# Linear attention in a vision tower: 128 patches as one block of keys and values, class tokens apart

### What is the reference?

```python
b, n, c = x.shape                       # 16, 129, 192 (x is layer-normed)
qkv = jnp.einsum('bnc,dc->bnd', x, qkv_w).reshape(b, n, 3, H, E)
q, k, v = qkv[:, :, 0], qkv[:, :, 1], qkv[:, :, 2]
q_ = jax.nn.relu(q) + SCALE
k_ = jax.nn.relu(k) + SCALE
kv = jnp.einsum('bnhe,bnhd->bhed', k_, v)
k_sum = jnp.sum(k_, axis=1)
z = 1.0 / (jnp.einsum('bnhe,bhe->bnh', q_, k_sum) + EPS)
out = jnp.einsum('bnhe,bhed->bnhd', q_, kv) * z[..., None]
return jnp.einsum('bnc,dc->bnd', out.reshape(b, n, c), proj_w) + proj_b
```

### Which lines change?

Keys and values of an item are made from its 128 patches alone, in one block of 128 partitions; the two PSUM banks now hold two items instead of two chunks. The class tokens of all 16 items are projected once, ahead of the loop, into 16 partitions of the output's bank. Their keys are multiplied by an identity, spread over 16 items, into cls_k_own, in which item b's slice holds only row b. Each key sum adds a second product, cls_k_own's slice with all class values. The buffers behind it are filled by GpSimd, and the identity comes by a DMA beside the weights.

```diff
--- before.py
+++ after.py
@@ -500,8 +500,12 @@
         mask = st.sb("mask", [HALF, 2, HALF])
         eps = st.sb("eps", [HALF, 1])
         q = st.sb("q", [HALF, 2, 2, N])
-        k = st.sb("k", [65, 2, 2, D])
-        v1 = st.sb("v1", [65, 2, 2, 2, HALF + 1])
+        k = st.sb("k", [PATCHES, 2, D])
+        v1 = st.sb("v1", [PATCHES, 2, 2, HALF + 1])
+        ident = st.sb("ident", [ITEMS, ITEMS])
+        cls_k = st.sb("cls_k", [ITEMS, D])
+        cls_k_own = st.sb("cls_k_own", [PATCHES, ITEMS, D])
+        cls_v1 = st.sb("cls_v1", [PATCHES, 2, HALF + 1])
         kv = st.sb("kv", [HALF, 2, 2, HALF])
         key_sum = st.sb("key_sum", [HALF, 2, 2, HALF])
         den = st.sb("den", [HALF, 2, N])
@@ -514,15 +518,19 @@
             sp.dma_start(w_proj[:], dram["linattn_proj"]).then_inc(loaded, 16)
             sp.dma_start(b_proj[:], dram["linattn_cols"]).then_inc(loaded, 16)
             sp.dma_start(mask[:], dram["head_mask"]).then_inc(loaded, 16)
+            sp.dma_start(ident[:], dram["ident"][0:ITEMS, 0:ITEMS]).then_inc(loaded, 16)
 
         layer_norm(nc, dram, h, xn, "linattn_norm", loads)
-        k_v_ps = st.ps("k_v_ps", [65, 2, 512])
+        k_v_ps = st.ps("k_v_ps", [PATCHES, 2, 512])
         kv_bank = st.ps("kv_ps", [HALF, 512])
         banks = {name: st.ps(name, [HALF, 512]) for name in ("q_ps", "num_ps", "den_ps", "o_ps")}
         q_ps, num_ps, den_ps, o_ps = (banks[name][:, 0:2 * N].rearrange("p (j n) -> p j n", j=2)
                                       for name in ("q_ps", "num_ps", "den_ps", "o_ps"))
+        o_bank = banks["o_ps"]
         kv_ps = kv_bank[:, 0:2 * (HALF + 1)].rearrange("p (j f) -> p j f", j=2)
-        names = ("ones_ready k_v_done q_done v_ready k_ready q_ready kv_done kv_ready den_done num_done den_ready "
+        cls_k_v_ps = o_bank[0:ITEMS, 0:2 * D]
+        xn_items = xn[:].rearrange("p j (b n) -> p j b n", n=N)
+        names = ("ones_ready cls_blank cls_done cls_v_ready cls_k_ready cls_own_ready k_v_done q_done v_ready k_ready q_ready kv_done kv_ready den_done num_done den_ready "
                  "rden_ready heads_ready proj_done h_ready").split()
         sem = {n: st.sem(n) for n in names}
 
@@ -533,22 +541,28 @@
             @block.gpsimd
             def _(pool):
                 pool.memset(eps[:], 1e-6).then_inc(sem["ones_ready"], 1)
-                pool.memset(v1[:, :, :, :, HALF:], 1.0).then_inc(sem["ones_ready"], 1)
+                pool.memset(v1[:, :, :, HALF:], 1.0).then_inc(sem["ones_ready"], 1)
+                pool.memset(cls_v1[:], 1.0).then_inc(sem["cls_blank"], 1)
+                pool.memset(cls_k_own[:], 0.0).then_inc(sem["cls_blank"], 1)
 
             @block.tensor
             def _(pe):
-                pe.wait_ge(loaded, 64)
+                pe.wait_ge(loaded, 80)
                 pe.wait_ge(sem["ones_ready"], 2)
 
                 def project_k_v(b):
-                    if b:
-                        pe.wait_ge(sem["k_ready"], b)
-                        pe.wait_ge(sem["v_ready"], b)
-                    for c, (c0, n) in enumerate(QCUT):
-                        for j in range(2):
-                            mm = pe.matmul(k_v_ps[:, c, 0:2 * D], xn[:, j, b * N + c0:b * N + c0 + n],
-                                           w_qkv[:, j, D:3 * D], start=(j == 0), stop=(j == 1))
+                    if b >= 2:
+                        pe.wait_ge(sem["k_ready"], b - 1)
+                    for j in range(2):
+                        mm = pe.matmul(k_v_ps[:, b % 2, 0:2 * D], xn[:, j, b * N + 1:(b + 1) * N],
+                                       w_qkv[:, j, D:3 * D], start=(j == 0), stop=(j == 1))
                     mm.then_inc(sem["k_v_done"], 1)
+
+                def project_class_k_v():
+                    for j in range(2):
+                        mm = pe.matmul(cls_k_v_ps, xn_items[:, j, :, 0], w_qkv[:, j, D:3 * D],
+                                       start=(j == 0), stop=(j == 1))
+                    mm.then_inc(sem["cls_done"], 1)
 
                 def project_q(b):
                     if b:
@@ -565,9 +579,9 @@
                     if b:
                         pe.wait_ge(sem["kv_ready"], 2 * b)
                     for j in range(2):
-                        for c, n in enumerate(KEYS):
-                            mm = pe.matmul(kv_ps[:, j, :], k[0:n, b % 2, c, j * HALF:(j + 1) * HALF],
-                                           v1[0:n, b % 2, c, j], start=(c == 0), stop=(c == 1))
+                        half = slice(j * HALF, (j + 1) * HALF)
+                        pe.matmul(kv_ps[:, j, :], k[:, b % 2, half], v1[:, b % 2, j], start=True, stop=False)
+                        mm = pe.matmul(kv_ps[:, j, :], cls_k_own[:, b, half], cls_v1[:, j], start=False, stop=True)
                     mm.then_inc(sem["kv_done"], 1)
 
                 def attend(b):
@@ -589,16 +603,21 @@
                     pe.wait_ge(sem["heads_ready"], b + 1)
                     if b:
                         pe.wait_ge(sem["h_ready"], 2 * b)
+                    else:
+                        pe.wait_ge(sem["cls_k_ready"], 1)
                     for m in range(2):
                         for j in range(2):
                             mm = pe.matmul(o_ps[:, m, :], w_proj[:, j, m * HALF:(m + 1) * HALF], heads[:, j, :],
                                            start=(j == 0), stop=(j == 1))
                     mm.then_inc(sem["proj_done"], 1)
 
+                project_class_k_v()
                 project_k_v(0)
                 project_q(0)
+                project_k_v(1)
+                pe.wait_ge(sem["cls_v_ready"], 1)
+                pe.wait_ge(sem["cls_own_ready"], 1)
                 sum_keys(0)
-                project_k_v(1)
                 project_q(1)
                 attend(0)
                 for b in range(ITEMS):
@@ -620,9 +639,8 @@
                     act.wait_ge(sem["k_v_done"], b + 1)
                     if b >= 2:
                         act.wait_ge(sem["kv_done"], b - 1)
-                    act.activation(v1[:, b % 2, :, :, 0:HALF],
-                                   k_v_ps[:, :, D:2 * D].rearrange("p c (j f) -> p c j f", j=2),
-                                   ACT.Copy).then_inc(sem["v_ready"], 1)
+                    act.activation(v1[:, b % 2, :, 0:HALF],
+                                   k_v_ps[:, b % 2, D:2 * D].rearrange("p (j f) -> p j f", j=2), ACT.Copy).then_inc(sem["v_ready"], 1)
 
                 def denominators(b):
                     act.wait_ge(sem["den_done"], b + 1)
@@ -630,6 +648,10 @@
                         act.wait_ge(sem["rden_ready"], b)
                     act.activation(den[:], den_ps, ACT.Identity, bias=eps[:]).then_inc(sem["den_ready"], 1)
 
+                act.wait_ge(sem["cls_blank"], 1)
+                act.wait_ge(sem["cls_done"], 1)
+                act.activation(cls_v1[0:ITEMS, :, 0:HALF], cls_k_v_ps[:, D:2 * D].rearrange("p (j f) -> p j f", j=2),
+                               ACT.Copy).then_inc(sem["cls_v_ready"], 1)
                 copy_values(0)
                 copy_values(1)
                 for b in range(ITEMS):
@@ -639,14 +661,14 @@
 
             @block.vector
             def _(dve):
-                dve.wait_ge(loaded, 64)
+                dve.wait_ge(loaded, 80)
 
                 def read_k(b):
                     dve.wait_ge(sem["k_v_done"], b + 1)
                     dve.wait_ge(sem["v_ready"], b + 1)
                     if b >= 2:
                         dve.wait_ge(sem["kv_done"], b - 1)
-                    dve.tensor_scalar(k[:, b % 2], k_v_ps[:, :, 0:D], 0.0, SCALE, ALU.max,
+                    dve.tensor_scalar(k[:, b % 2], k_v_ps[:, b % 2, 0:D], 0.0, SCALE, ALU.max,
                                       ALU.add).then_inc(sem["k_ready"], 1)
 
                 def read_q(b):
@@ -679,7 +701,15 @@
                         dve.scalar_tensor_tensor(out=tile, in0=o_ps[:, m, :], scalar=b_proj[:, 0, m:m + 1], in1=tile,
                                                  op0=ALU.add, op1=ALU.add).then_inc(sem["h_ready"], 1)
 
+                dve.wait_ge(sem["cls_v_ready"], 1)
+                dve.tensor_scalar(cls_k[:], cls_k_v_ps[:, 0:D], 0.0, SCALE, ALU.max,
+                                  ALU.add).then_inc(sem["cls_k_ready"], 1)
                 read_k(0)
+                dve.wait_ge(sem["cls_blank"], 2)
+                dve.wait_ge(sem["cls_k_ready"], 1)
+                dve.tensor_tensor(cls_k_own[0:ITEMS], cls_k[:].unsqueeze(1).broadcast_to([ITEMS, ITEMS, D]),
+                                  ident[:].unsqueeze(2).broadcast_to([ITEMS, ITEMS, D]),
+                                  ALU.mult).then_inc(sem["cls_own_ready"], 1)
                 read_q(0)
                 mask_heads(0)
                 read_k(1)
```

### What did one profiled run look like?

How to read it: one execution, slowest core, us unless ns; L and a number is a source line. 1 busy time by engine, 2 the same in 40 slices (tenths; PEclk the granted TensorE clock), 3 DMA queues, 4 the chain that set the end, 5 groups by cost and what they waited for, 6 DMA issues and landing times. The chain is left out here.

```text
span 2570.0 us, 32435 instructions
## 1 busy us (share of the span) xinstructions
PE 2131.3 (83%) x10456; PEld 1529.1 (60%) x10456; DVE 1474.4 (57%) x2450; ACT 1049.4 (41%) x2353; POOL 1166.1 (45%) x918
## 2 busy tenths in 40 slices
PE   7897619957999999999877689889996999935996
PEld 5565317735556555565535468745674657725995
DVE  6466404444999999999995645451244236651222
ACT  3213103316888888888863433221121113411221
POOL 1200455541898988989974320031143135423221
PEclk9696759956999999999997579879895979957997
DMA  7003123350111111111110000040122000061112
GB/s 275 11 1 83 45 74 104 103 144 34 39 45 51 50 51 42 43 51 50 51 33 26 1 12 2 16 110 12 35 75 66 1 1 1 1 172 61 37 37 82
DMA packets 74280, 136.71 MB, mean 53 GB/s; under 512 B 13817, under 2 KB 61064, under 8 KB 69189
## 3 DMA queue, kind: packets, MB, share of 16 engines
q1 hardware_dynamic: 60038, 109.12, 14.2%
q0 software_dynamic: 14080, 25.53, 2.9%
HBM read 91.36 MB, written 46.28 MB: 54 GB/s over the span
## 5 line engine op out<-in xcount | busy, mean ns | idle before, releaser
L1969 POOL TENSOR_TENSOR mamba_seen<-mamba_state,mamba_c_all 128x774 f32<-128x774 f32 x256 | 440.9, 1740 | 84.9 <-DVE mamba_state L2266 81.3
L2266 DVE TENSOR_TENSOR_SCAN mamba_state<-mamba_decay,mamba_inject_ps 128x774 f32<-128x774 f32 x256 | 450.0, 1758 | 1.9 <-ACT mamba_decay L2175 1.9
L2049 PE MATMUL mamba_y_ps<-mamba_seen,bimamba_ident 128*128 128x387 f32 x1024 | 376.2, 489 | 1.7 <-POOL mamba_seen L1969 1.5
L2175 ACT ACTIVATE mamba_decay<-mamba_dt,mamba_A 128x256 f32<-128x256 f32 x768 | 329.6, 499 | 10.6 <-DVE mamba_state L2266 9.0
L2252 DVE TENSOR_TENSOR mamba_inject_ps<-mamba_dtu,mamba_b_ps 128x774 f32<-128x774 f32 x256 | 248.1, 969 | 22.7 <-PE mamba_b_ps L2035 13.5
L2049 PEld LDWEIGHTS mamba_y_ps<-mamba_seen,bimamba_ident 128*128 128x128 f32 x1024 | 176.5, 192 | 86.6 <-POOL mamba_seen L1969 4.2
L2964 POOL TENSOR_TENSOR collab_keys<-collab_k_all,collab_mixing 108x1548 f32<-108x1548 f32 (+1 forms) x32 | 89.8, 2827 | 142.6 <-POOLq L67 83.9
L2035 PE MATMUL mamba_b_ps<-mamba_parts,bimamba_sel 128*128 128x258 bf16 x256 | 72.0, 281 | 61.7 <-DVE mamba_inject_ps L2252 58.2
L1509 POOL DMA_INDIRECT geluexp_z<-geluexp_mlp_sent_rows,geluexp_mlp_rows x40 | 53.0, 1326 | 151.7 <-DVE geluexp_mlp_sent_rows L1606 147.3
L1534 PE MATMUL geluexp_mlp_hid_ps<-geluexp_mlp_xt,geluexp_mlp_held 96*128 96x128 f32 x960 | 116.3, 279 | 0.0
L1534 PEld LDWEIGHTS geluexp_mlp_hid_ps<-geluexp_mlp_xt,geluexp_mlp_held 96*128 96x128 f32 x960 | 115.0, 196 | 0.0
(11 more groups left out here) (698 smaller groups left out, 4836.1 us busy)
## 6 DMA issues: line engine op xcount, KB each, us to landing
mamba_c_all<-mamba_c SPq DMA_DIRECT2D x32, 1032.0 KB, 5.5
grouped_xs<-embed_empty SPq DMA_DIRECT2D x1, 7760.0 KB, 27.5
grouped_mlp_rows<-grouped_xs SPq DMA_DIRECT2D x20, 388.0 KB, 3.3
grouped_x_tok<-grouped_z SPq DMA_DIRECT2D x16, 384.0 KB, 6.3
geluexp_up<-in_geluexp_up SPq DMA_DIRECT2D x1, 4608.0 KB, 26.7
geluexp_down<-in_geluexp_down SPq DMA_DIRECT2D x1, 4608.0 KB, 37.2
shared_xs<-embed_empty SPq DMA_DIRECT2D x1, 3880.0 KB, 34.7
geluexp_xs<-embed_empty SPq DMA_DIRECT2D x1, 3880.0 KB, 41.2
```

The costliest lines, as they stand in the source:

```text
L1969: pool.tensor_tensor(seen[:, s % SEEN_BUFS].rearrange("p (c n) -> p c n", c=IC), state[:, s % STATE_BUFS].rearrange("p (c n) -> p c n", c=IC),
L2049: mm = pe.matmul(y_ps[:, i, 0:PART], ident[:], seen[:, s % SEEN_BUFS, i * PART:(i + 1) * PART], start=False, stop=(n == STATES - 1))
L2175: ins = act.activation(decay[:, buf, c, :, a:b], by_item(dt[:, t % 2])[:, c, :, a:b], ACT.Exp, scale=A[:, back(t), c, n:n + 1])
L2266: dve.tensor_tensor_scan(flat[0], flat[1], flat[2], 0.0, ALU.mult, ALU.add).then_inc(sem["scanned"], 1)
```

### What were the times without the change?

| | |
|---|---|
| median of 3 runs | 2570.25 us (2565.87 to 2571.46) |
| span of the profiled execution (its own time, first to last instruction) | 2570.0 us |
| TensorE busy, whole span | 2131.3 us (83%) |
| VectorE busy | 1474.4 us (57%) |
| ScalarE busy | 1049.4 us (41%) |
| GpSimd busy | 1166.1 us (45%) |
| key-and-value matmuls, first and last start | 104.8 and 204.9 us |
| output projection matmuls, first and last start | 121.9 and 218.6 us |

### What was expected?

TensorE was taken to bound the stretch where the change acts; 15 x 1.33 = 20 us gained by the projection, less 3 us at the start, made 17 us less: 2553 us, range 2547 to 2560.

### Faster or slower?

Change in run time: -0.97%.

| | before | after |
|---|---|---|
| median | 2568.1 us (4 runs, 2565.87 to 2571.46) | 2544.22 us (4 runs, 2537.71 to 2547.39) |
| ratio after to before | | 0.9903, 95% interval 0.9887 to 0.9919 |
| span of the profiled execution | 2570.0 us | 2545.7 us |
| linear attention, first matmul to first matmul of the router behind it | 104.83 to 224.53: 119.7 us | 103.36 to 194.68: 91.3 us |
| period of one item | 6.58 us | 4.62 us |

By the ratio the kernel became 24.9 us faster (0.0097 x 2568), 20.8 to 29.0 us by the interval; the two medians lie 23.9 us apart. The stage itself became 28.4 us shorter.

The account below looks back on a forecast made before the run.

Parts of the forecast that it names:

- Who bounds the stage: Linear attention's steady stretch: TensorE, busy all 26.00 us of 26, stays the bound; VectorE, 17.23 us, falls a little.
- The projection's gain: Key-and-value projection per item: four matmul records instead of eight in 2.67 us, so about 1.33 us less.
- The key sum "should leave its length as it is": Key sum per item: still four matmuls, more partitions but the same columns streamed, so no change in length.
- The start: Ahead of the first key sum: masked product, waits for class copies and longer lower-clock stretch cost 3 us more.
- The stretch at the lower clock: At the stage's start: the stretch at granted clock 0.79 becomes longer, part of the 3 us.
- The masked product: Ahead of the first key sum: 3072 elements, at most 3.9 us, partly hidden by queries and item 1's projection.
- The sum: Whole change: 20 us gained by items 1 to 15, less 3 us at the start, gives 17 us less.
- The way to a slower kernel: Wait before first key sum halves the clock for the stage: 14 items at 10.5 us, about 2625 us; slower: chance 0.03.

### Why was the prediction right in its direction and wrong in its size?

The prediction was 2553 us with a range of 2547 to 2560; the kernel took 2544.22 us (ratio 0.9903, interval 0.9887 to 0.9919).

**What caused the outcome.** The linear attention became 28.4 us shorter in the trace, by two gains of the same change on TensorE, which bounds the stage's steady loop. An item took 6.58 us there before and 4.62 us after. The larger gain is the projection of keys and values, four records per item in place of eight: 1.29 us per item. The smaller is the key sum, 0.67 us per item. Its eight matmul records per item stayed eight, but before, matmuls over 64 rows and over 65 rows alternated, and now all run over 128. In the kernel before, 65 rows in every key-sum matmul (the token that lies in both chunks counted twice) took 0.67 us of 6.58 us from each item; in the kernel after, 64 rows in the class product (the key sum's second product, which adds the class token) put 0.67 us back, and 65 rows there put nothing back. Over 13 periods of the loop the kernel before took 85.5 us, the new projection with the class product over 64 rows 68.8 us, and the kernel after 60.1 us.

**Who bounds the stage: right.** The prediction said that TensorE stays the bound and that VectorE still keeps up. TensorE was busy all 26 us of a steady 26 us after the change, and VectorE finished its output addition 0.34 us before the next reciprocal began. Per item VectorE's work fell, as forecast, from some 4.4 us (17.23 x 6.58 / 26) to 3.9 us (21.80 x 4.62 / 26). The loop's end is another matter: from the fourteenth output projection to the fifteenth every kernel took 4.30 us, with the old key sum and with the new one.

**The projection's gain: right.** It was put at 1.33 us per item, half of the 2.67 us up to the key sum. Measured: 1.29 us, from four records 0.322 us apart that fell away. Of the 2.67 us, 0.09 us belonged to the key sum's late start.

**The key sum "should leave its length as it is": this step failed.** The forecast put the key sum's gain at nothing; it measured 0.67 us per item. The argument was that rows do not matter where the streamed columns stay the same. That held between 65 and 128 rows, which ran alike, and not for 64 rows among others. The argument looked at each matmul alone and did not ask why the old key sum took 1.26 us for eight matmul records of 97 columns, 0.157 us each, while the neighbouring query records with 129 columns took 0.11 us. A shorter stream that takes longer was the sign of a cost outside the streaming, and the trace of the kernel before held it.

**The start: the right sign, put too high.** The class tokens' block was to cost 3 us, beyond what item 0's shorter projection pays for. From the stage's first matmul to its first output projection the kernel after took 15.2 us and the kernel before 17.1 us. The projection gains of items 1 and 2 (2.6 us) and the key-sum gains of items 0 and 1 (1.2 us) lie in that stretch, so the block cost some 1.9 us. The stretch at the lower clock did become longer: from 107 to 113 us the granted clock was 0.63, and 0.76 before. The masked product itself took 3.3 us, estimated at most 3.9 us.

**The sum.** The stage was forecast to lose 20 - 3 = 17 us and lost 28.4: some 19.3 us by the projection (15 items) and 9.9 us by the key sum (15 items), less 1.9 us at the start, and 1.1 us more at the stage's end, whose cause stays open. So the key sum is 9.9 of the 11.4 us that were missing. The forecast missed the median by only 8.8 us: it set out from 2570.25 us, the median of three runs, where four gave 2568.1, and the medians fell by 23.9 us where the traced stage lost 28.4. That the 8.8 us lie near the key sum's gain is chance.

**The way to a slower kernel** was that the wait ahead of the first key sum drops the clock for the rest of the stage. In the kernel after, the granted clock was 0.63 from 107 to 113 us and 1.00 from 113 us on through the steady loop; it did not happen. With the class product over 64 rows it was 0.72 from 113 to 119 us in the one traced execution, and 1.00 behind that.

In the one profiled execution the rest of the program gave back some 4 us of the 28.4 (the span fell by 24.3 us): group attention, whose code is the same, had a granted clock of 0.92 in its first 43 us, where the execution before had 1.00, and took 171.6 us where it took 167.5 before. With the class product over 65 rows the linear attention was as long (91.4 us), the group attention took 167.2 us and the span was 2536.9 us; so this give-back came with one execution and not with the change.

### What carries over to other kernels?

When a row of matmuls starts further apart than its neighbours although it streams fewer columns, ask what sets the spacing before taking the length as given. Here it was matmuls over 64 rows between ones over 65 and more; padding the small one by a single row, of zeros if need be, costs nothing in the stream and takes the changes away, and where sizes must differ, grouping them lowers their number, here from four per item to two. Compare starts of records: their durations overlap and hide this.

### What did the runs show of the hardware?

A change between matmuls over 64 rows and over 65 or more cost some 0.166 us at a clock of 1.00: 0.09 us at the change (0.175 us from start to start where 0.085 is usual) and 0.076 us at the next spacing (0.161 us). With four changes per item (64 and 65 rows in turns) the eight key-sum records took the stream 0.67 us longer than with none (65 rows throughout), and with two changes (the 64-row ones first) 0.33 us longer. Between 65, 96 and 128 rows no change cost anything. The Trainium skill, page TensorEngine Tiling (Array Packing), section Tiling Modes, states that "Changing tiling mode (not just tile) drains the TensorE", and its section Performance Considerations names 2x row tiling for a contraction of 64. The traces fit that, at 0.166 us for a change between 64 rows and more; that the tiling mode changed there, no record shows.

The unchanged group attention pays much the same, in the kernel before too. Its product over 49 rows stands between ones over 96 rows; in the timeline its four records of 129 columns take 0.58 us (1541.51 to 1542.09), where four of 0.110 us would take 0.44, and the eight records behind them 0.96 us (1542.09 to 1543.05), where eight like them take 0.88 us in the linear attention.

```profile
1541.51 0.65 PE L2699 MATMUL groupattn_group_ps<-groupattn_gwt 49*65 49x129 f32 x4
1542.09 1.12 PE L2726 MATMUL groupattn_o_ps<-groupattn_heads,groupattn_w_proj 96*96 96x129 f32 x8
1543.05 0.32 PE L2666 MATMUL groupattn_v_ps<-groupattn_w_qkv,xn 96*65 96x192 f32 x1
```

The weight loads themselves were not longer. In the kernel with the class product over 64 rows, the answer for the key sum's tile gives (ns min/median/max, first and last start):

```profile
L583 PEld LDWEIGHTS linattn_kv_ps<-linattn_v,linattn_k x64: 159/163/166, 112.1 to 191.8; 128*96 128x96 f32 x64
...
L584 PEld LDWEIGHTS linattn_kv_ps<-linattn_cls_v,linattn_cls_k_own x64: 156/158/159, 112.5 to 192.1; 64*96 64x96 f32 x64
```

0.163 us for 128 rows and 0.158 us for 64, both with 96 columns. The Trainium skill, page TensorE: Matmul & The Clock Gate, section LDWEIGHTS (loading the stationary operand), says that a load's time goes by its columns and not by its rows; this trace agrees. What changes is when a load starts. With 65 rows throughout, every load of the key sum in the steady loop starts within 0.003 us behind the start of the matmul ahead, so it runs while that one streams, and the matmuls follow every 0.085 us. At a change the trace shows the load waiting: with the 64-row matmuls first, the last of them starts at 156.588 us, the load of the first 65-row matmul only at 156.759, and that matmul at 156.761. The next load starts at 156.841 and its matmul at 156.922; the load after that, at 156.923, is early again. Both longer spacings thus go with loads that start late, the first by some 0.17 us and the second by 0.08. That the load waits for TensorE to drain is argued and not shown.
